# A decoder layer on 8 cores: row-wise attention loads, a last group of sums and two operand tiles moved across a stage border, an output operand in half tiles

## What was changed

- The parts of a head (q, k, v) and of the gate and up weights are cut by partitions (16 or 32 rows with all columns) and no longer by columns (128 rows with 512 or 528 columns). The bytes, the number of parts and their places in the order of issue stay.
- The four sums of the last quad are formed by GpSimd at the start of the fourth stage; the third ends without them. The tiles that they read are placed where pieces of `b12` lie later.
- The first two `ar` tiles take the place of two gate and up buffers, and SyncE loads them at the end of the third stage.
- `oc` has four buffers of 128 x 2048 (8 heads) for two of 128 x 4096, and the W products run both row tiles over the first 8 heads, then both over the last 8.
- ScalarE issues the fourth stage's first loads of `ds` and x after a group of P1.

```diff
             def load_head(e, h, k):
...
                 if k < 4:
-                    d, r = qn[i][:, k * 512:(k + 1) * 512], qscr[rows, k * 512:(k + 1) * 512]
+                    z = slice(k * 32, (k + 1) * 32)
+                    d, r = qn[i][z, :], qscr[r0 + k * 32:r0 + (k + 1) * 32, :]
...
-                    c = slice((k - 6) * 512, (k - 5) * 512)
-                    d, r = kk[i][:, c], kscr[rows, c]
+                    z = (k - 6) * 16
+                    d, r = kk[i][z:z + 16, :], kscr[r0 + z:r0 + z + 16, :]
...
-                    d, r = vv[i][:, c], vscr[rows, c]
+                    z = (k - 14) * 16
+                    d, r = vv[i][z:z + 16, :], vscr[r0 + z:r0 + z + 16, :]
...
-                    e.dma_start(out=gw[i % 2][:, c], in_=gate_d[r0:r0 + 128, c]).then_inc(gu_in[i % 2], 16)
+                    e.dma_start(out=gw[i % 2][z:z + 32, :], in_=gate_d[r0:r0 + 32, :]).then_inc(gu_in[i % 2], 16)
...
-                            if u % 8 == 7:
+                            if u % 8 == 7 and u < NGU - 1:
                                 for k in range(4):
                                     later[n + 1 + k].append(("sum", u // 8, k))
...
+                g.wait_ge(h_set, NGU - 4)
+                g.wait_ge(h_out[A11], 16 * 4)
+                for n in range(2):
+                    e.dma_start(out=(gw0, uw0)[n][:], in_=hscr[A11 * 128:(A11 + 1) * 128, n * 2048:(n + 1) * 2048]).then_inc(
+                        ar_in[n], 16)
...
                 for j in range(7):
-                    g.wait_ge(h_out[j], 16 * NHC)
+                    g.wait_ge(h_out[j], 16 * (NHC - 1))
...
-            oc = [sb(f"oc{i}", [128, NH * 256], BF16) for i in range(2)]
+            ar = [gw0, uw0] + [sb(f"ar{i}", [128, 2048], BF16) for i in range(2, NA)]
+            oc = [sb(f"oc{i}", [128, NH * 128], BF16) for i in range(4)]
...
+                            if n < 2:
+                                continue
+                            if c == NHC // 2 - 1:
+                                g.wait_ge(h_out[j], 16 * NHC)
...
+                                if n >= 4:
+                                    op, ow, opr, _ = OCS[n - 4]
+                                    if z == 0:
+                                        g.wait_ge(oc_used, (n - 4) // 2 + 1)
+                                    else:
+                                        g.wait_ge(bank_mm, BANK[op, ow, 2 * opr + 1])
+                                e.dma_start(out=oc[n % 4][:], in_=oscr[pair * 128:(pair + 1) * 128,
+                                                                       z * 2048:(z + 1) * 2048]).then_inc(oc_in[n % 4], 16)
...
                 load_piece(e, b11, b11_in[3], 0, 0, 3)
+                for k in range(4):
+                    put_sum(e, g, NHC - 1, k)
...
+                for j in range(7):
+                    g.wait_ge(h_out[j], 16 * NHC)
                 for k in range(NPI):
                     used(g, 0, "P2", 2 * k)
                     load_piece(e, b12, b12_in, 2, 0, k)
...
+                        for pr in range(4):
+                            for z in range(2):
+                                n = OC[p, name, pr, z]
+                                g.wait_ge(oc_in[n % 4], 16 * (n // 4 + 1))
+                                for tt in (2 * pr, 2 * pr + 1):
+                                    if z == 0:
+                                        bank_ready(p, name, tt)
+                                    for hh in range(8 * z, 8 * z + 8):
...
+                used(g, 0, "P1", 2)
                 load_ds(0)
```

More of the change, by code:

```diff
@@ L548, in build @@
         hd0 = kctx.enter_context(nc.sbuf_tensor("hd0", [128, HW], BF16))
+        gw0 = kctx.enter_context(nc.sbuf_tensor("gw0", [128, D], BF16))
+        uw0 = kctx.enter_context(nc.sbuf_tensor("uw0", [128, D], BF16))
         cctx = gctx.enter_context(ExitStack())
@@ L559, in head_tiles @@
             qp[i] = hd[:, S + 32 * VS + OWN:HW]
-            gw[i] = sbc(f"gw{i}", [128, D], BF16)
-            uw[i] = sbc(f"uw{i}", [128, D], BF16)
+            gw[i] = gw0 if i == 0 else sbc(f"gw{i}", [128, D], BF16)
+            uw[i] = uw0 if i == 0 else sbc(f"uw{i}", [128, D], BF16)
         head_tiles(0)
@@ L601, in load_head @@
             def load_head(e, h, k):
-                rows = slice(h * 128, (h + 1) * 128)
-                i = h % 2
+                r0, i = h * 128, h % 2
                 if k < 4:
-                    d, r = qn[i][:, k * 512:(k + 1) * 512], qscr[rows, k * 512:(k + 1) * 512]
+                    z = slice(k * 32, (k + 1) * 32)
+                    d, r = qn[i][z, :], qscr[r0 + k * 32:r0 + (k + 1) * 32, :]
                 elif k < 6:
@@ L610, in load_head @@
                 elif k < 14:
-                    c = slice((k - 6) * 512, (k - 5) * 512)
-                    d, r = kk[i][:, c], kscr[rows, c]
-                else:
-                    c = slice((k - 14) * 4 * VS, (k - 13) * 4 * VS)
-                    d, r = vv[i][:, c], vscr[rows, c]
+                    z = (k - 6) * 16
+                    d, r = kk[i][z:z + 16, :], kscr[r0 + z:r0 + z + 16, :]
+                else:
+                    z = (k - 14) * 16
+                    d, r = vv[i][z:z + 16, :], vscr[r0 + z:r0 + z + 16, :]
                 e.dma_start(out=d, in_=r).then_inc(hd_in[i], 16)
             def load_gu(e, i, k):
-                c = slice((k // 2) * 512, (k // 2 + 1) * 512)
-                r0 = IORD[i] * 128
+                z = (k // 2) * 32
+                r0 = IORD[i] * 128 + z
                 if k % 2 == 0:
-                    e.dma_start(out=gw[i % 2][:, c], in_=gate_d[r0:r0 + 128, c]).then_inc(gu_in[i % 2], 16)
+                    e.dma_start(out=gw[i % 2][z:z + 32, :], in_=gate_d[r0:r0 + 32, :]).then_inc(gu_in[i % 2], 16)
                 else:
-                    e.dma_start(out=uw[i % 2][:, c], in_=up_d[r0:r0 + 128, c]).then_inc(gu_in[i % 2], 16)
+                    e.dma_start(out=uw[i % 2][z:z + 32, :], in_=up_d[r0:r0 + 32, :]).then_inc(gu_in[i % 2], 16)
             @blk.sync
@@ L792, in build @@
         b21 = [hd0[:, a * 512:b * 512] for a, b in PIECE]
+        b12 = [dctx.enter_context(nc.sbuf_tensor(f"b12_{k}", [128, (PIECE[k][1] - PIECE[k][0]) * 512], BF16, side="right"))
+               for k in (1, 2)]
+        NA = 5
+        ar_in = sems("d_ar_in", NA)
         b11_in, b21_in = sems("d_b11_in", NPI), sem("d_b21_in")
@@ L815, in build @@
             tg = sbc("tg", [128, 512], F32)
-            hst = [sbc(f"hst{i}", [128, 1024], BF16) for i in range(5)]
-            hs2, hs3 = sbc("hs2", [128, 1024], BF16), sbc("hs3", [128, 1024], BF16)
+            hsx = [b12[k // 3][:, (k % 3) * 1024:(k % 3 + 1) * 1024] for k in range(6)]
+            hst, hs2, hs3 = hsx[:4] + [sbc("hst4", [128, 1024], BF16)], hsx[4], hsx[5]
             gs = sbc("gs_s", [128, NIC], F32)
@@ L911, in hslot, with put_h, put_sum @@
             def hslot(quad, k):
-                return 4 * (quad % 2) if k == 0 else k
+                return 4 * ((quad + 1) % 2) if k == 0 else k
+            def put_h(e, j, quad, tile):
+                e.dma_start(out=hscr[j * 128:(j + 1) * 128, quad * 1024:(quad + 1) * 1024],
+                            in_=tile[:, :]).then_inc(h_out[j], 16)
+            def put_sum(e, g, quad, k):
+                n = 4 * quad
+                a11, a21, a12, a22 = (hst[hslot(quad, j)] for j in range(4))
+                if k == 0:
+                    g.wait_ge(h_out[S3], 16 * quad)
+                    e.tensor_tensor(hs3[:, :], a11[:, :], a21[:, :], ALU.subtract).then_inc(hs_set, 1)
+                    g.wait_ge(hs_set, n + 1)
+                    put_h(e, S3, quad, hs3)
+                elif k == 1:
+                    e.tensor_tensor(a21[:, :], a21[:, :], a22[:, :], ALU.add).then_inc(hs_set, 1)
+                    g.wait_ge(hs_set, n + 2)
+                    put_h(e, S1, quad, a21)
+                elif k == 2:
+                    g.wait_ge(h_out[S2], 16 * quad)
+                    e.tensor_tensor(hs2[:, :], a21[:, :], a11[:, :], ALU.subtract).then_inc(hs_set, 1)
+                    g.wait_ge(hs_set, n + 3)
+                    put_h(e, S2, quad, hs2)
+                else:
+                    g.wait_ge(h_out[A11], 16 * (quad + 1))
+                    e.tensor_tensor(a11[:, :], a12[:, :], hs2[:, :], ALU.subtract).then_inc(hs_set, 1)
+                    g.wait_ge(hs_set, n + 4)
+                    put_h(e, S4, quad, a11)
             @blk.sync
@@ L948, in store_o @@
                                     in_=ot[q % 2][:, z * 256:(z + 1) * 256]).then_inc(o_out[q % 2], 16)
[L950 to L975, removed]
                 for ev_ in EVC:
@@ L1008, in b_gp @@
                             g.wait_ge(h_set, 2 * ev_[1] + 2)
-                            put_h((A11, None, A12, A22)[k], quad, hst[hslot(quad, k)])
+                            put_h(e, (A11, None, A12, A22)[k], quad, hst[hslot(quad, k)])
                     elif ev_[0] == "sum":
```

(39 more changed lines are left out.)

## What the kernel has to compute

```python
xn = layernorm(x)                                   # x: 4 x 4096 x 2048
q_c  = rms(xn @ wq_down.T);  kv_c = rms(xn @ wkv_down.T)
q_nope, q_pe = q_c @ wq_up.T, rope(q_c @ wq_rope.T) # 16 heads, 128 + 64
k_nope, v    = split(kv_c @ wkv_up.T);  k_rope = rope(xn @ wk_rope.T)
probs = softmax(causal(([q_nope,q_pe] . [k_nope,k_rope]) / sqrt(192)))
s   = (probs @ v) @ wo.T
hdn = silu(xn @ gate_w.T * gate_s) * (xn @ up_w.T * up_s)   # 5632 wide
g   = silu((hdn @ down_w.T) * down_s)
out = x + s * g
```

## Where the time went without the edit

| | |
|---|---|
| time before, median of 3 (lowest, highest) | 4331.59 us (4033.95, 4541.92) |
| the profiled execution's own time | 4067.85 us |
| its span, slowest core (core 2) | 4066.2 us |
| spans of all cores | 4004.2 to 4066.2 us |
| mean granted TensorE clock, core 2 | 0.950 |
| TensorE matmul busy | 3611.0 us (89%) |
| TensorE busy, granted clock, DMA share, 1600 to 2000 us (third stage) | 390.02 of 400 us, 0.99, 0.92 |
| the same, 3190 to 3330 us (border of the third and fourth stage) | 90.69 of 140 us, 0.80, 0.75 |
| the same, 3330 to 3700 us (fourth stage, first half) | 328.80 of 370 us, 0.97, 0.82 |
| the same, 3700 to 4066 us (fourth stage, second half) | 348.69 of 366 us, 0.99, 0.62 |
| `oc` load, 1024 KB: median from issue to landing | 10.4 us |
| `ar` load, 512 KB: median from issue to landing | 5.8 us |

### Profiler output for the unedited kernel

One profiled execution on the slowest core, in us unless ns is written; L12 is line 12 of the kernel. 1 busy time (PEld: TensorE's weight loads), 2 busy tenths in 40 slices (PEclk: granted clock), 3 DMA queues, 4 the chain that ended last, 5 costly groups with the idle time before them and its releaser, 6 DMA issues.

```text
span 4066.2 us, 62139 instructions; the slowest of 8 cores (4004.2 to 4066.2 us)
## 1 busy us (share of the span) xinstructions
PE 3611.0 (89%) x21385; PEld 1865.6 (46%) x21776; DVE 1869.0 (46%) x3600; ACT 1135.4 (28%) x1528; POOL 1054.6 (26%) x1523
## 2 busy tenths in 40 slices
PE   0787769999879999999999999998999679889999
PEld 0333225555545555555555555554555334334444
DVE  1534432223346665566665666665665132223223
ACT  1212211111234444444443444443443100000000
POOL 0211120101314444444344444444342200000000
PEclk9878779999989999999999999999999889999999
DMA  9434426343689889989899888999899676896566
GB/s 195 120 111 137 130 72 168 113 126 121 175 168 147 145 138 158 142 141 151 135 151 143 147 146 141 155 149 135 134 145 142 160 194 174 222 236 208 180 207 197
DMA packets 861042, 626.22 MB, mean 154 GB/s; under 512 B 705856, under 2 KB 759360, under 8 KB 850496
## 3 DMA queue, kind: packets, MB, share of 16 engines
q1 hardware_dynamic: 738288, 333.21, 40.4%
q0 software_dynamic: 96528, 208.21, 27.5%
q10 hardware_dynamic: 25920, 80.80, 6.7%
HBM read 429.61 MB, written 124.78 MB: 136 GB/s over the span
## 4 chain that ended last, share of the span: by engine, by line
PE 78%; DMA 12%; DVE 3%; issue 2%; SPq 2%; ACT 2%; POOL 0%; DVEq 0%; ACTq 0%; POOLq 0%
PE ps_u L1073 14%; PE ps_g L1073 14%; PE bk L1350 11%; PE ps_o L1058 6%; PE ps_s L1038 5%; PE ps_s L1041 5%; PE ps_mm L367 4%; PE ps_p L718 4%; PE bk L1365 4%; DMA pt<-pp 3%; PE ps_p L730 3%; PE ps_kv L367 3%; PE ps_p L723 3%; DMA oc<-oscr 2%; PE ps_r L702 2%
## 5 line engine op out<-in xcount | busy, mean ns | idle before, releaser
L1156 ACT ACTIVATE pp<-ps_s,bia,scq 128x1024 bf16<-128x1024 f32 (+3 forms) x640 | 687.5, 1075 | 1038.4 <-DVE bia L1102 561.5
L1096 DVE TENSOR_REDUCE nmx<-ps_s 128x1 f32<-128x1024 f32 (+3 forms) x640 | 678.6, 1060 | 562.7 <-PE ps_s L1041 351.5
L1073 PE MATMUL ps_u<-xc,uw 128*128 128x512 bf16 x2728 | 631.7, 381 | 4.8 <-PE ps_o L1058 0.2
L1073 PE MATMUL ps_g<-xc,gw 128*128 128x512 bf16 x2726 | 629.4, 380 | 4.7
L1350 PE MATMUL bk<-b,ar 128*128 128x512 bf16 x1726 | 382.3, 381 | 36.3 <-DMA ar<-hscr 34.0
L1038 PE MATMUL ps_s<-hd 128*128 128x512 bf16 x1215 | 330.7, 350 | 93.7 <-ACT pp L1156 75.5
L1073 PEld LDWEIGHTS ps_u<-xc,uw 128*128 128x128 bf16 x2816 | 269.7, 98 | 294.7 <-issue 6.7
L1073 PEld LDWEIGHTS ps_g<-xc,gw 128*128 128x128 bf16 x2816 | 269.2, 98 | 293.1 <-issue 3.9
L986 POOL TENSOR_SCALAR ost<-oacc,linv 128x128 bf16<-128x128 f32 x256 | 154.7, 604 | 868.3 <-DVE linv L1119 864.7
L1058 PE MATMUL ps_o<-hd,pt 128*128 128x129 bf16 x4352 | 360.1, 222 | 4.4 <-DMA pt<-pp 3.0
L1041 PE MATMUL ps_s<-kro,hd 128*128 128x512 bf16 x1279 | 346.0, 353 | 0.1
(11 more groups left out here) (139 smaller groups left out, 3822.4 us busy)
## 6 DMA issues: line engine op xcount, KB each, us to landing
ar<-hscr SPq DMA_DIRECT2D x154, 512.0 KB, 5.8
xb<-xk ACTq DMA_DIRECT2D x32, 1024.0 KB, 6.0
oc<-oscr SPq DMA_DIRECT2D x32, 1024.0 KB, 10.4
hscr<-hst POOLq DMA_DIRECT2D x110, 256.0 KB, 3.7
gw<-gateP POOLq DMA_DIRECT2D x176, 128.0 KB, 5.8
uw<-upP POOLq DMA_DIRECT2D x176, 128.0 KB, 6.4
vscr<-stv SPq DMA_DIRECT2D x64, 264.0 KB, 2.4
hd<-vscr POOLq DMA_DIRECT2D x128, 132.0 KB, 4.8
```

The costliest lines, as they stand in the source:

```text
L1073: mm = e.matmul(bk[:], W[:, dc * 128:(dc + 1) * 128], xc[hf][:, dc * 512:(dc + 1) * 512], start=(dc == 0), stop=(dc == NDC - 1))
L1096: e.tensor_reduce(nmx[n % 8][:], r3(ps_s[n % 2][:], 2)[:, :, 0:w], AX.XY, ALU.max, negate=True)._wait_ge(sc_done, n + 1).then_inc(max_set, 1)
L1156: e.activation(r3(pp[n % NP][:, 0:2 * w], 2), r3(ps_s[n % 2][:], 2)[:, :, 0:w], AF.Exp, bias=bia[n % 8][:], scale=scq[:, i:i + 1])._wait_g ...
```

## Expected

TensorE was taken to bound the touched stages, leaving its idle time and lost clock to win. Border 22 us plus 3 of clock, output operand 30 and attention 10 made 65 us off about 4050: 3985 us, range 3915 to 4060.

## Timing with the edit

New time over old: 1.0127, so slower.

The kernel after takes 4088.14 us (median of 4 runs, 4076.25 to 4094.64); its time is 1.0127 of that of the kernel before, 95% interval 1.0112 to 1.0143. It is slower, by 1.3%. One die of a chip at times runs at a lower clock for a whole execution, which is why medians of all runs differ (the kernel before has 4182.77 us here); the ratios leave such runs out, and of the kernel with all loads by columns, whose profiled execution was one on cores 0 to 3, cores 4 to 7 are the ones to read.

The account below looks back on a forecast made before the run.

Parts of the forecast that it names:

- Attention gains 10 us: Attention stage: longer rows mean fewer packets, cutting waits for exponentials that hang partly on late transposes; 10 us, least certain.
- The strongest way to end slower: Attention loads: 16-partition parts hold up transposes, 3 us on each of 32 groups, 96 us; chance of slower 0.08.
- The border: Before P1: release some 13 us earlier and the first operand's 9.7 us wait gone; about 22 us, the surest term.
- 3 us of clock: At the border before P1: 13.5 us of idling should cost less clock than 28; 3 us more.
- Half output tiles gain 30 us: Fourth stage: four half tiles give loads 10.4 us to land, cutting the 44.3 us of output operand waits; 30 us.

## Afterwards

### Why the prediction was wrong

The kernel became slower because the parts in which k and v are loaded were cut to 16 neighbouring partitions. That made the attention stage 60 us longer (2070.8 to 2130.4 us, medians of 8 cores), and everything else that the change did won back only part of it. With all loads cut by columns again and the rest of the change kept, attention took 2060.7 us and the kernel 0.9950 of the time before; with the same parts on every eighth partition, in packets of the same sizes and number, it took 0.9990. Crossing the two sides settled it: neighbouring rows of device memory written to every eighth partition took 0.9985 of the time before, every eighth row written to neighbouring partitions 1.0127, the ratio of the whole change. Of the other parts of the change, the half output tiles won some 20 us and the shorter border nothing that lasted.

The forecast was 3985 us, faster by 1.6% of its base of 4050; the kernel takes 4088 us. Its steps:

- *Attention gains 10 us, since longer rows mean fewer packets.* This step failed, in sign: attention lost 60 us. There are fewer packets (58,640 for 96,528 on the queue of the loads that GpSimd issues), but their number was not the cost. A packet of 8448 bytes, a row of v, took 1028 ns at the median (here and below from 1300 to 3000 us, mean of the cores' medians); the kernel before moved v in packets of 4224 bytes at 182 ns, since four of its short rows already made one packet. On every eighth partition packets of 8448 bytes took 605 ns, and those of 8192 bytes, rows of k, 567 ns for 872. Sixteen packets of one k part that started together at 1644.8 us on core 3 took 1.17 to 1.25 us each, 131,072 bytes at 105 to 112 GB/s; that is one of the slow groups, for the sixteen before it, 0.3 us earlier, took 0.31 us.

  Meanwhile the DMA transposes of the probabilities came late, and an exponential of ScalarE waits until the tile that it overwrites has been transposed. On core 3 the transposes' 256-byte packets took 56 ns on average when one started while an 8448-byte packet was in flight, and 29 ns otherwise (38 and 27 ns before, on core 2, beside packets of 4224 bytes; 42 and 27 ns beside 8448 bytes on every eighth partition). That the slow writes themselves hold up the transposes is how these averages read; the runs show the cause, neighbouring partitions, and the late transposes, not the way between them. The exponentials waited 163 us for transposes (mean of the cores, 1300 to 3000 us), 54 before. Over the whole of attention TensorE waited 120 us for the exponentials, 72 before, which is 48 of the 60 us; the granted clock was 0.973 there and 0.983 before (means), which by estimate, 1% of 2070 us, covers the other 12 to 14.
- The Trainium skill, "SBUF — State Buffer", section "Door 1: The DMA port swizzle", has the rule: partitions 0 to 15 reach 4 of 16 ports and 104 GB/s, measured with 1 MiB, and 0 to 31 reach 8. The 105 to 112 GB/s of the slow group agree with it, and so does the median packet of 567 ns on every eighth partition, where an estimate from that page of the Trainium skill (8 ports of 27.2 GB/s) gives 0.60 us for a part; the medians on neighbours, 872 ns, are below the 1.2 us that the same estimate gives with 4 ports. The Trainium skill, "DMA: Bandwidth & Descriptors", section "Back-pressure in remote DMA", says that stalled writes also stall the other queues of their DMA engine; it speaks of transfers between cores, and the slower transposes here fit it for loads from device memory too.
- *The strongest way to end slower: parts of 16 partitions keep few DMA engines or ports busy and hold up the transposes; 96 us, 4080 us.* This was the mechanism, though an end slower by over 2% had a chance of only 0.08. That 4080 us came so near is luck in part: it has a net loss of 86 us in attention, which was 60, and gains of 55 us elsewhere, of which some 10 came. Nothing in the trace of before spoke against it: the DMA share there was 0.92 in attention, and the exponentials already waited for transposes. The sum should have set this risk against a gain of 10 us that no row showed.
- *The border, TensorE's idle time between the third and fourth stage, gains 22 us, and 3 us of clock.* Half right. It fell from 28.6 to 12.2 us (means), 16 us. The first operand's landing is gone from it as forecast (0.4 us left of 9.7). But the release came 7 us earlier and not 13: GpSimd issued its last stores 13 us sooner behind the last hidden tile (2.8 us for 15.7, means), yet these two stores of 64 KB now took 6.0 to 9.0 us to land, where they took 1.9 to 2.3; they are issued just behind a weight load of 768 KB, and whether that is why was not tried. No run shows the 3 us of clock: in the first two products behind the border, P1 and P2, the granted clock was 0.87 before (core 2), 0.90 after (core 3) and 0.84 with columns and whole output tiles (core 4). Nor was the gain kept: with the loads by columns and whole output tiles, so that of the change little but the border was left, the kernel took 1.0004 of the time before (0.9980 to 1.0027), and the fourth stage was 18 us longer (848.5 to 866.9 us, means of cores 4 to 7). In that kernel the loads of the left operand landed after 11.0 to 15.4 us (medians by tile) during the first P1 and P2, and after 8.8 before; the stores of the sums, which used to fill the gap, now run beside them. That the transfers only moved is how it reads; it was not tried alone.
- *Half output tiles gain 30 us.* The mechanism was right and the size somewhat too large. In a pair that differs in nothing else the output products became 23 us shorter (268.4 to 245.8 us, means of cores 4 to 7) and the wait for the output operand fell from 44.0 to 9.0 us (core 4), but 8 us came back in the second P1 and P2, and the two kernels differ by 0.5%, about 20 us.

### What to carry to other kernels

What a load cost the transposes beside it went with where its partitions lie, not with its packet count: 16 neighbours made attention 2130.4 us, 16 partitions spread by eight 2067.6 with the same packets. So cut a tile by columns, or by a stride over partitions, and not into 16 neighbours, above all where an engine waits for transposes that run beside the load. When a change has one term that rows support and another that is only hoped for, look for the row that could make the hoped-for one negative. And price a gap that is removed in front of a stage with many transfers together with that stage: here 16 us less of border went with 18 us more behind it, and the time stayed at 1.0004.

### What the runs showed of the hardware that was not expected

Parts of 32 neighbouring partitions cost attention nothing here: with gate and up cut so and the heads by columns it took 2058.8 us, with all by columns 2060.7. Loads of 128 rows of 1056 bytes appear in the trace as packets of 4224 bytes, four rows in one, so cutting by columns did not make the small packets that the diff suggests; by their counts the rows of 1024 bytes of q and k were joined too, while those of gate and up stayed packets of 1024 bytes. And packets of 8448 bytes to every eighth partition cost little over the column cut, 7 us of attention (2067.6 against 2060.7 us).
